# Router score differences on GpSimd, and expert products two to four of VectorE placed among the router's operations

**Trace summary.** How to read it: one execution, slowest core, us unless ns; L and a number is a source line. 1 busy time by engine, 2 the same in 40 slices (tenths; PEclk the granted TensorE clock), 3 DMA queues, 4 the chain that set the end, 5 groups by cost and what they waited for, 6 DMA issues and landing times.

```text
span 196.3 us, 4167 instructions
## 1 busy us (share of the span) xinstructions
PE 185.6 (95%) x1261; PEld 145.3 (74%) x1262; DVE 166.2 (85%) x495; ACT 136.5 (70%) x377; POOL 65.1 (33%) x161
## 2 busy tenths in 40 slices
PE   7999999899799999999999999999999999998970
PEld 2686789878678696967778696968778696967750
DVE  6679599878998898989897997989898898988685
ACT  2633440176998877979797987979697977978440
POOL 7250922210371316026222603252171306021243
PEclk9999999999999999999999999999999999999996
DMA  5949900000010282064119204610831281010003
GB/s 131 237 92 310 321 11 0 3 0 2 0 44 18 71 257 58 3 172 154 56 36 270 76 5 106 221 57 5 237 119 27 74 252 58 5 53 3 0 0 107
DMA packets 20243, 17.94 MB, mean 91 GB/s; under 512 B 5877, under 2 KB 16254, under 8 KB 20222
## 3 DMA queue, kind: packets, MB, share of 16 engines
q1 hardware_dynamic: 19422, 17.29, 29.7%
q10 hardware_dynamic: 800, 0.39, 0.7%
HBM read 16.93 MB, written 0.75 MB: 90 GB/s over the span
## 4 chain that ended last, share of the span: by engine, by line
PE 87%; DVE 8%; ACT 2%; issue 2%; DVEq 0%; ACTq 0%
PE bank L922 68%; PE bank L1105 17%; DVE xn L863 1%; ACT hidden L573 1%; DVE neg_s L813 1%; DVE hidden L660 1%; ACT q_both L541 1%; PE bank L942 1%; DVE stats L851 1%; PE bank L1022 0%; DVE x_sb L875 0%; PE bank L1046 0%; PE bank L1170 0%; DVE xnT_lo L752 0%; DVE ahead_by L690 0%
## 5 line engine op out<-in xcount | busy, mean ns | idle before, releaser
L573 ACT ACTIVATE hidden<-neg_s,neg_max 128x512 f32<-128x512 f32 (+3 forms) x128 | 71.0, 555 | 17.1 <-DVE neg_max L813 15.4
L813 DVE CUSTOM_DVE_ANT_0 neg_s<-bank,bias_sb,neg_null_now 128x512 f32<-128x512 f32 (+3 forms) x128 | 65.6, 546 | 12.5 <-PE bank L922 12.1
L1105 PE MATMUL bank<-ident,hidden 128*128 128x128 f32 x320 | 48.5, 275 | 0.1
L922 PE MATMUL bank<-k_hi,q_both 128*128 128x512 f32 (+3 forms) x128 | 45.4, 360 | 2.0 <-DVE q_both L746 1.2
L1105 PEld LDWEIGHTS bank<-ident,hidden 128*128 128x128 f32 x320 | 36.5, 141 | 2.7 <-issue 0.4
L922 PE MATMUL bank<-probsT,v_sb 128*64 128x256 f32 (+3 forms) x264 | 38.0, 430 | 0.0
L922 PE MATMUL bank<-k_lo,q_one 65*128 65x512 f32 (+3 forms) x128 | 37.5, 323 | 0.0
L922 PEld LDWEIGHTS bank<-k_hi,q_both 128*128 128x128 f32 x128 | 24.2, 189 | 10.1 <-issue 5.4
L264 ACT ACTIVATE probsT<-bank 128x512 f32<-128x512 f32 x40 | 23.6, 590 | 8.8 <-PE bank L1105 8.4
L922 PEld LDWEIGHTS bank<-probsT,v_sb 128*64 128x64 f32 x264 | 16.4, 136 | 17.2 <-issue 15.4
L266 DVE COPY probsT<-bank 128x512 f32<-128x512 f32 x40 | 27.5, 687 | 1.3 <-PE bank L1105 0.6
(11 more groups left out here) (150 smaller groups left out, 234.1 us busy)
## 6 DMA issues: line engine op xcount, KB each, us to landing
bias_sb<-fside_16xSxS_dram SPq DMA_DIRECT2D x8, 512.0 KB, 5.5
inv_wide<-inv_dram SPq DMA_DIRECT2D x28, 128.0 KB, 2.9
bias_sb<-fside_16xSxS_dram SPq DMA_DIRECT2D x8, 384.0 KB, 4.6
bias_sb<-fside_16xSxS_dram SPq DMA_DIRECT2D x8, 256.0 KB, 3.9
bias_sb<-fside_16xSxS_dram SPq DMA_DIRECT2D x8, 128.0 KB, 3.1
wq_sb<-L_cond_Wq_dram SPq DMA_DIRECT2D x1, 512.0 KB, 3.8
wo_sb<-L_cond_Wo_dram SPq DMA_DIRECT2D x1, 512.0 KB, 8.6
out_dram<-x_sb SPq DMA_DIRECT2D x3, 128.0 KB, 1.8
```

Source lines behind the costliest of these rows:

```text
L573: nc.scalar.activation(probs[:, b, h, at_t[t]:at_t[t] + w], neg_s[:, (b + i) % 2, off:off + w], ACT.Exp, bias=neg_max[:, b, h * QT + t:h * ...
L813: nc.vector.tensor_tensor_reduce(out=neg_s[:, (b + i) % 2, off:off + w], in0=S_BANK[(b + i) % 2][:, off:off + w], in1=bias_sb[:, par, h, a ...
L922: return nc.tensor.matmul(o, a, b, start=start, stop=stop, skip_group_check=loose)
L1105: last = nc.tensor.transpose(T_BANK[(b + i) % 2][:, cols(c)], probs[:, b, h, at:at + P], ident[:])
```

**Starting point.**

- time, median of 3 runs: 198.65 us (198.3 to 199.05)
- the profiled execution's own time: 198.2 us
- its span in the trace: 196.3 us
- granted TensorE clock, mean over the span: 0.992
- busy: PE, DVE, ACT, POOL: 95%, 85%, 70%, 33%
- chain that ended last: PE, DVE, ACT, issue: 87%, 8%, 2%, 2%

**Computes.**

```python
logits = (x @ wt.T + repeat(g @ wg.T)) / 2
scores = softmax(logits)                       # 1024 tokens x 8 experts
topk_w, topk_idx = top_k(scores, 2)
topk_w = topk_w / (topk_w.sum(-1) + 1e-20)
gp, up = leaky(x @ w_gate[e]), x @ w_up[e]     # each expert, and a shared one
y_all = (gp * up) @ w_down[e]
y = (y_all[topk_idx] * topk_w).sum() + shared
x = x + y
x = x + attention(x)                           # not touched
```

**Modification.** The tile `ahead_by`, the differences of the scores, is written by GpSimd instead of VectorE. VectorE announces the scores with a semaphore `score_ok`, GpSimd announces the differences with `ahead_by_ok`. Where VectorE made the differences it now makes the products of steps 2 and 3; the product of step 4 comes after the counting of the ranks. Before, the product of step 2 stood after the comparison, that of step 3 after the counting, and that of step 4 after the weights.

```diff
@@ GpSimd
             split_wq(0, 0)
             split_wq(1, 1)
+            other = score[:].unsqueeze(2).broadcast_to([P, U, E, E])
+            own = score[:].unsqueeze(3).broadcast_to([P, U, E, E])
+            pool.wait_ge(score_ok, 1)
+            pool.tensor_tensor(ahead_by[:].rearrange("p u (e f) -> p u e f", f=E), other, own, ALU.subtract).then_inc(ahead_by_ok, 1)
             pool.wait_ge(ld["null"], 32)
             pool.wait_ge(weight_ok, 1)
@@ VectorE
-            step(nc.vector.tensor_tensor(score[:], expo[:], wide(total[:]), ALU.mult))
-            step(nc.vector.tensor_tensor(four(ahead_by[:]), other(score[:]), own(score[:]), ALU.subtract))
+            nc.vector.tensor_tensor(score[:], expo[:], wide(total[:]), ALU.mult).then_inc(score_ok, 1)
+            t1_step(2)
+            t1_step(3)
+            dve.wait_ge(ahead_by_ok, 1)
             dve.wait_ge(earlier_ok, 1)
             step(nc.vector.tensor_tensor(ahead[:], ahead_by[:],
                                          earlier[:].rearrange("p e f -> p (e f)").unsqueeze(1).broadcast_to([P, U, E * E]),
                                          ALU.is_gt))
-            t1_step(2)
             step(nc.vector.reduce_sum(rank[:], four(ahead[:]), AX.X))
-            t1_step(3)
+            t1_step(4)
+            dve.wait_ge(score_ok, 1)
             step(nc.vector.scalar_tensor_tensor(out=chosen[:], in0=rank[:], scalar=1.5, in1=score[:],
                                                 op0=ALU.is_lt, op1=ALU.mult))
...
             nc.vector.tensor_tensor(weight_split[:, :, E:2 * E], weight[:], weight_split[:, :, 0:E].bitcast(f32),
                                     ALU.subtract).then_inc(weight_ok, 1)
-            t1_step(4)
             t1_step(5)
```

More of the change, by code:

```diff
@@ L203, in moe_then_attention_program @@
         turned_ok, first_ok = sems("turned_ok first_ok")
+        score_ok, ahead_by_ok = sems("score_ok ahead_by_ok")
         q_ps, qhi_ok, qlo_ok, qone_ok = sems("q_ps qhi_ok qlo_ok qone_ok", B)
@@ L684, in _ @@
             step(nc.vector.reciprocal(total[:], total[:]))
-            step(nc.vector.tensor_tensor(score[:], expo[:], wide(total[:]), ALU.mult))
-            other = lambda a: a.unsqueeze(2).broadcast_to([P, U, E, E])
-            own = lambda a: a.unsqueeze(3).broadcast_to([P, U, E, E])
+            nc.vector.tensor_tensor(score[:], expo[:], wide(total[:]), ALU.mult).then_inc(score_ok, 1)
+            t1_step(2)
+            t1_step(3)
             four = lambda a: a.rearrange("p u (e f) -> p u e f", f=E)
-            step(nc.vector.tensor_tensor(four(ahead_by[:]), other(score[:]), own(score[:]), ALU.subtract))
+            dve.wait_ge(ahead_by_ok, 1)
             dve.wait_ge(earlier_ok, 1)
```

**Outcome.** Run time stayed within half a per cent, down by 0.43%.

Measured in turn on one chip, the changed kernel took 197.73 us (median of 12 runs, 197.12 to 198.15) and the kernel before 198.42 us (198.03 to 199.38). The ratio is 0.9957, with a 95% interval of 0.9939 to 0.9974. So the two ratios put the change at 0.2 to 0.4%, some 0.3 to 0.9 us; the interval of the second reaches just past 1.

A forecast was written before the change was run, and what follows sets the result against it. The prediction took a VectorE-to-TensorE handshake, not TensorE, to bound the kernel around the change. Two stops of 0.53 us would go, a new wait would give back a quarter microsecond: 198.65 - 0.8 = 197.85 us, range 197.2 to 198.8.

The forecast's parts named there:

- 0.53 is lost twice: Expert steps: TensorE stops 0.53 us before the matmuls at 16.66 and at 20.06, each released by an expert product.
- 0.81 was predicted there: Transposes of the weights on TensorE: they would start near 20.05 instead of 20.86.
- The subtraction of 0.69 leaves DVE: Router: GpSimd would subtract in about 1.31 us, ending near 15.9, hidden while VectorE makes products two and three.
- held by its matmuls: VectorE's product three, during GpSimd's subtraction: it would start only near 15.7, as it waits for its matmuls.
- a slow subtraction: GpSimd's broadcasts, reading eight-element runs, take 3 us; transposes 0.5 us later, time 199.15 us; slower overall had chance 0.09.
- The weights are ready near 19.9 instead of 19.4: End of the router on VectorE: the weights come later because product four now stands before them.
- a new wait of TensorE: Before the transposes: up matmuls end near 19.7, then TensorE waits for the weights until 20.05, giving back a quarter microsecond.
- About 0.8 survives to the end: Behind the transposes: chained TensorE, ACT and VectorE work passes the gain of about 0.8 us to the kernel's end.

The follow-up runs named there:

- second comparison: The whole changed kernel timed again, unaltered, beside the kernel before: 198.08 against 198.54 us, ratio 0.9984 (0.9960 to 1.0007).

**Why the prediction was right, and where it was not.**

The prediction was 197.85 us, with a range of 197.2 to 198.8, and 0.58 on a change within 0.5%. Measured were 197.73 us and a ratio of 0.9957, and 0.9984 in a second comparison. The size was right, but not every step behind it was. In part the number itself is luck: it was 0.8 taken off 198.65, the median of three runs, while the twelve runs beside the changed kernel gave 198.42; the fall of the medians was 0.69 us, and 0.46 in the second comparison. The base was 0.23 too high and the fall 0.11 too large, and the two errors partly cancel.

**The main cause.** TensorE stood twice in the expert steps, 0.53 us each, because the up matmuls of a step wait for VectorE's product of two steps before, and VectorE was busy with the router. The change moves these products ahead of router work. With it the transposes of the weights start 7.21 us after the router's first maximum instead of 8.09: 0.88 us. The deciding move is that of product four (the product of step 4, for which the up matmuls of step 6 wait). With it put back behind the weights only 0.07 of the 0.88 us was left and the kernel took 198.43 against 198.39 us; moved alone in the old kernel it brought 0.63. The other 0.25 came only with products two and three moved as well.

**"0.53 is lost twice", as if both stops counted.** Only half right. Taking away the first stop alone (the change with product four put back) brought 0.07 us, as TensorE then stood 1.07 us at the second one instead of 0.53. The sum itself was made at the transposes, behind both, so that it did not suffer: 0.81 was predicted there and 0.88 measured.

**"The subtraction of 0.69 leaves DVE", and is hidden on GpSimd.** It is hidden: GpSimd took 1.04 us, not the 1.31 taken from its addition, and was done 0.77 ahead of the comparison. But that it leaves VectorE was no part of the gain at the transposes. The prediction itself had product three "held by its matmuls" and did not draw the conclusion: VectorE stands 0.68 us there, and the subtraction fits in. With VectorE subtracting in that gap the transposes came after the same 7.21 us, and the kernel took 198.09 against 198.39 us (0.9952 to 0.9991). With GpSimd subtracting and the old order it took 199.39 against 198.39 us, and the transposes came 0.39 later than before.

**The rival: a slow subtraction.** That the broadcasts would cost GpSimd 3 us, and make the kernel slower, did not happen: it took 1.04. Nor did its reading slow VectorE: product two took 0.68 us beside it and 0.69 before. The Trainium skill, "SBUF — State Buffer", section "Who interferes with whom", has a VectorE instruction with two inputs from SBUF contend with a GpSimd instruction that reads SBUF. The products take one input from PSUM; these two durations agree with that.

**"The weights are ready near 19.9 instead of 19.4", with a new wait of TensorE.** Right in the main. The last weight operation starts 6.93 us after the router's first maximum (19.34 - 12.41) instead of 6.41 (19.18 - 12.77), 0.52 later, and TensorE loses 0.38 ahead of the transposes, where the prediction gave back a quarter of a microsecond.

**"About 0.8 survives to the end."** This step failed. In both traces of the changed kernel only 0.45 to 0.47 us reach the attention (28.97 us from the router's first maximum before, 28.50 and 28.52 after), because VectorE stands 0.47 us ahead of its product of step 9 with its waits over. That is no price of the new order: with one harmless instruction more at VectorE's start the stand was gone and 0.84 us arrived. It came with the move to GpSimd, which took one instruction out of VectorE's stream: that product is the 64th instruction that the trace records on VectorE in all three traces with the stand, and the 65th or 67th in all seven without. With VectorE subtracting, in the new order, there was no stand, and 28.97 - 28.17 = 0.80 us arrived. The Trainium skill, "Runtime: NRT & Kernel Launch", section "Instruction fetch mechanics", says that an engine's sequencer fetches its instructions in blocks over a DMA queue of its own while it executes, and that crossing into the next block is mostly hidden. The stand would fit a crossing that isn't hidden, and a packet of an instruction queue starts 0.66 to 0.67 us after that product's start in the three traces with the stand, and 0.77 to 0.92 us ahead of it in the others. That the stand depends on the place in the stream is shown; that it is such a fetch is likely, and not shown.

**How much the time shows.** The times scatter by 1 us and more from run to run, and the comparisons' intervals are 0.35 to 0.6% wide. They show that the change is no loss beyond 0.07%, and in one of two comparisons a gain; 0.88 at the transposes and 0.47 at the attention are the traces' numbers. What becomes of the 0.4 us between the two in the whole time is open: without the stand the kernel took 197.70 and 197.84 us, no less than 197.73.

**What to carry to other kernels.**

When a producer engine is late for TensorE, look first for the operations that TensorE will wait for next, and move those ahead of work with a later deadline; of several stops in a row, the last one ahead of a common meeting point decides, and a gain at an earlier one is waited away there. Moving work to another engine pays only if the engine that is spared has something else to do at that time: a gap as long as the operation (0.68 against 0.69 us here) says that it does not. A gain of this size should be followed in the trace to two or three later places, as a shift of one instruction can take half of it: here 0.88 us became 0.47.

**What the runs showed of the hardware.**

- VectorE stood 0.46 to 0.47 us ahead of one instruction whose waits were over, in all three traces of two kernels, and not in those of the other kernels. It was the 64th recorded instruction of VectorE in the three traces, and the 65th or 67th in the others. One or three more instructions ahead of it took the stand away.
- GpSimd's subtraction of 128x512 with broadcast inputs (64 values per partition, read repeatedly) took 1.04 us, its addition of 128x512 with plain inputs 1.29 to 1.31. VectorE took 0.69 for the same subtraction.
- In eight of the ten traces TensorE has stands of 0.15 to 0.77 us in the attention that the profile puts down to "issue". They differ from execution to execution, but their places recur: ten stands lie near 94, 111, 130, 147 and 165 us, each ahead of the first score matmul (`k_hi,q_both`) of a pass of the attention's loop. Seven of them end 1.00 to 1.05 us before a 16 KB packet of an instruction queue starts, the other three 1.6 to 3.0 us before. They may be a part of the scatter of the times; no run separates that.
